# A scan over four chains: the first pair leads by three levels instead of five, and the tail of the second pair is rearranged

## The diff under test

- `LEAD` goes from 10 to 6. The order was 30 slots of three chains and 10 of two; it is now 18 of three (0, 1 and alternately 2 or 3), 16 of four, and 6 of two. Late slots: 31 to 39 before, 34 to 39 after.
- In late slots VectorE sums the second half of the tokens in two pieces of two lanes, and makes the new state of the slot before (`finish_late`) in place of GpSimd. ScalarE starts the root's guess right after the squares.
- The first pair's work beside the scan starts one position earlier relative to that pair's end, and takes four positions to its placing, not six. Its `modulate_wide` leaves the way to the gate: scale and shift of the second layernorm are applied to the transposed rows as they leave PSUM (`mod_t`), and the rows to be scattered get them separately.
- The second pair uses the same `turn` and `apply` operations: the residual x is added in PSUM by a product with the identity, and variance and normalisation run on VectorE, the inverse root on GpSimd. Its first q·v is put one position earlier, on VectorE.
- The fetch of the first pair's results is put at expert step 22 of the second pair, not 30; their store at 33, not 34.

```diff
-    LEAD = 10
+    LEAD = 6
-    FETCH_AT, STORE_AT = 30, 34
+    FETCH_AT, STORE_AT = 22, 33
...
             else:
 
+                put(at - 1, "qv_own", b0)
+                put(at - 1, "turn", "qv", b0)
                 put(at, "finish_own", b1)
                 put(at, "qv_own", b1)
-                put(at, "proj", b0)
-                put(at, "proj_out", b0)
-                put(at, "proj", b1)
-                put(at, "residual", b0)
-                put(at, "squares", b0)
-                put(at, "proj_out", b1)
-                put(at, "variance", b0)
+                put(at, "apply", "proj", b0)
+                put(at, "centre", b0)
+                put(at, "variance_own", b0)
                 put(at, "inverse_power", b0)
-                put(at, "residual", b1)
-                put(at, "modulate_pool", b0)
-                put(at, "steps", 2)
-                put(at, "squares", b1)
-                put(at, "variance", b1)
+                put(at, "steps", 1)
+                put(at, "turn", "qv", b1)
+                put(at, "steps", 1)
+                put(at, "apply", "proj", b1)
+                put(at, "centre", b1)
+                put(at, "variance_own", b1)
+                put(at, "normalise_own", b0)
                 put(at, "inverse_power", b1)
-                put(at, "modulate", b1)
-                put(at, "shift", b0)
-                put(at, "shift_own", b1)
                 put(at, "steps", 3)
-                put(at, "gate", b0)
+                put(at, "turn", "h2", b0)
+                put(at, "modulate_wide", b0)
+                put(at, "normalise_own", b1)
                 put(at, "steps", 1)
-                put(at, "gate", b1)
+                put(at, "apply", "gate", b0)
                 put(at, "steps", 1)
+                put(at, "turn", "h2", b1)
+                put(at, "modulate_wide", b1)
+                put(at, "steps", 1)
+                put(at, "apply", "gate", b1)
                 put(at, "choose", pair)
...
                 run_beside(n, {"scatter_early": scatter})
-                if 1 <= n < STAGES:
+                if 1 <= n <= LAST_EARLY + 1:
                     finish(n - 1)
+                run_beside(n, {"qv": qv})
...
+                    nc.scalar.activation(h_t[:], ps_v[:], ACT.Identity, scale=mod_t[:, 1, b:b + 1],
+                                         bias=mod_t[:, 0, b:b + 1]).then_inc(v_free, 1)
...
+            def finish_late(n):
+
+                b, level = order[n]
+                dve.wait_ge(own_scaled, n + 1)
+                for half, ready in ((0, late_half_ready), (1, late_state_ready)):
+                    at = slice(half * J // 2, (half + 1) * J // 2)
+                    tt(q_sb[:, b, at], left[:, n % LEFTS, at], z[:, n % 2, at], ALU.add).then_inc(ready, 1)
...
                 if late:
-                    sum_half(n, 1)
+                    if scattering:
+                        sum_half(n, 1, slice(0, 2))
+                    sum_half(n, 1, slice(2, LANES))
+                    soften(n)
                 elif n < STAGES:
                     k = weights_of_mix(n)
                 if 1 <= n <= STAGES:
                     inverse_of_root(n - 1)
                     scale(n - 1)
                 if late:
-                    soften(n)
+                    finish_late(n - 1)
                     k = weights_of_mix(n)
```

More of the change, by code:

```diff
@@ L85, in waits_for_neighbour, with sums_until @@
         return before(n) == n - 2 and n >= 2
-    def nth(k):
-        return k + 1 if k < B else k - 1
+    def sums_until(n):
+        return sum(3 if waits_for_neighbour(m) else 2 for m in range(n + 1))
+    FIRST_LATE = next(n for n in range(STAGES) if waits_for_neighbour(n))
+    LAST_EARLY = FIRST_LATE - 2
+    assert all(waits_for_neighbour(n) for n in range(FIRST_LATE, STAGES))
     SA, CA, GA, SB, CB, GB = range(6)
@@ L280, in adaln_block @@
         refined, last_state_ready = sem("refined"), sem("last_state_ready")
-        spread_parts, wide_root_ready, normal_parts, wide_scaled = (
-            [sem(f"{n}{b}") for b in range(2)] for n in ("spread_parts", "wide_root_ready", "normal_parts", "wide_scaled"))
+        late_half_ready, late_state_ready = sem("late_half_ready"), sem("late_state_ready")
+        mod_t_ready, h2_scaled = sem("mod_t_ready"), sem("h2_scaled")
+        spread_parts, wide_root_ready, normal_parts = (
+            [sem(f"{n}{b}") for b in range(B)] for n in ("spread_parts", "wide_root_ready", "normal_parts"))
         lead_ready, second_exp, chosen_ready, place_ready, weight_ready, back_row_ready = (
@@ L314, in adaln_block @@
             at = order.index((b1, LEVELS - 1)) + 1
-            put(at - 1, "qv", b0)
             if pair < PAIRS - 1:
-                put(at, "turn", "qv", b0)
+                put(at - 1, "qv", b0)
+                put(at - 1, "turn", "qv", b0)
                 put(at, "qv", b1)
[L319 to L334, removed]
+                put(at, "apply", "proj", b0)
+                put(at, "spread", b0)
+                put(at, "turn", "qv", b1)
+                put(at, "normalise", b0)
+                put(at + 1, "apply", "proj", b1)
+                put(at + 1, "spread", b1)
+                put(at + 1, "turn", "h2", b0)
+                put(at + 1, "normalise", b1)
+                put(at + 1, "modulate_wide", b0)
+                put(at + 2, "apply", "gate", b0)
+                put(at + 2, "turn", "h2", b1)
+                put(at + 2, "modulate_wide", b1)
+                put(at + 3, "apply", "gate", b1)
+                put(at + 3, "choose", pair)
+                put(at + 3, "count", pair)
+                placed = at + 4
                 put(placed, "second_exp", pair)
@@ L448, in adaln_block @@
             for kind, *of in beside.get(n, ()):
[L449 to L454, removed]
+                if kind == "apply":
+                    t_use["apply", *of] = 2 * len(t_use) + T_EARLY
+                    h_users.append((("turn", TURNED[of[0]], of[1]), ("apply", *of)))
+                if kind == "turn":
+                    v_use["turn", *of] = len(v_use) + V_EARLY
                 if kind == "count":
@@ L493, in right_count, with state_of, half_of @@
             return 16 * sum(len(rows_of(order[m][1])) for m in range(n % LEFTS, n + 1, LEFTS) if 1 << order[m][1] >= J)
+        def state_of(n):
+            return (state_ready, n + 1) if n <= LAST_EARLY else (late_state_ready, n - LAST_EARLY)
+        def half_of(n):
+            return (half_ready, n + 1) if n <= LAST_EARLY else (late_half_ready, n - LAST_EARLY)
         def chunk_blocks(q):
@@ L573, in _ @@
                 dst, src, mid = left[:, into], q_sb[:, b], J // 2
-                ready = max(before(n) + 1, n - LEFTS + 1)
                 if level == 0:
                     sp.wait_ge(v_free, v_use["q", b] + 1)
+                if n >= LEFTS:
+                    sp.wait_ge(*state_of(n - LEFTS))
                 if d < J:
-                    if ready > 0:
-                        sp.wait_ge(state_ready, ready)
+                    if level > 0:
+                        sp.wait_ge(*state_of(before(n)))
                     sp.dma_start(dst[:, d:J], src[:, 0:J - d]).then_inc(left_in[into], 16)
@@ L687, in qv @@
             def qv(b):
-                pool.wait_ge(state_ready, order.index((b, LEVELS - 1)) + 1)
+                pool.wait_ge(*state_of(order.index((b, LEVELS - 1))))
                 tt(q_sb[:, b], q_sb[:, b], v_sb[:, b], ALU.mult).then_inc(qv_ready[b], 1)
[L691 to L696, removed]
             tag_count = [5]
@@ new lines, in inverse_power @@
+                steps = iter(range(1, 6))
+                tt(st[:, 3], st[:, 1], minus_half[:], ALU.pow).then_inc(wide_root_ready[b], 1)
+                pool.wait_ge(wide_root_ready[b], next(steps))
+                tt(st[:, 5], st[:, 3], st[:, 3], ALU.mult).then_inc(wide_root_ready[b], 1)
+                pool.wait_ge(wide_root_ready[b], next(steps))
+                tt(st[:, 6], st[:, 5], st[:, 1], ALU.mult).then_inc(wide_root_ready[b], 1)
+                pool.wait_ge(wide_root_ready[b], next(steps))
@@ new lines, in inverse_power @@
+                nc.gpsimd.tensor_scalar(st[:, 6], st[:, 6], -0.5, 1.5, ALU.mult, ALU.add).then_inc(wide_root_ready[b], 1)
+                pool.wait_ge(wide_root_ready[b], next(steps))
+                tt(st[:, 7], st[:, 6], st[:, 3], ALU.mult).then_inc(wide_root_ready[b], 1)
+            def modulate_wide(b):
+                s = b % 2
+                pool.wait_ge(normal_parts[b], J if b < 2 else 1)
+                if b >= 2:
+                    pool.wait_ge(scattered[b - 2], 16 * 2 * J)
+                into = h2[:, s * J:(s + 1) * J, 0:C]
+                tt(into, v_sb[:, b], mod[:, b, CB:CB + 1, :].to_broadcast([P, J, C]), ALU.mult).then_inc(h2_scaled, 1)
+                pool.wait_ge(h2_scaled, b + 1)
+                tt(into, into, mod[:, b, SB:SB + 1, :].to_broadcast([P, J, C]), ALU.add).then_inc(h2_ready[b], 1)
```

(145 more changed lines are left out.)

71 lines of the change are left out of this document (22 added, 49 removed).

## The computation

```python
h = _layernorm(x) * (1 + ca) + sa
W = polar factor of W_scan_raw
q, v = h @ W_up.T, h @ W_v.T
for d in (1, 2, 4, ..., 512):                      # 10 levels of a parallel scan
    left = concat([identity] * d, q[:, :-d])       # q shifted by d tokens
    q = combine(left, q)
# combine: 4 lanes of 32; vv = (left + q) @ W; scores = left_l . q_m * 32**-0.5;
#          z = softmax(scores) @ vv; z = rms_norm(z) / (1 + lane); return left + z
x = x + ga * ((q * v) @ W_proj.T)
h = _layernorm(x) * (1 + cb) + sb
x = x + gb * moe(h)                                # 8 experts of 128x512x128, the best 2 of each token
```

## Where the time went without the edit

| what | value |
|---|---|
| median of 3 executions | 864.04 us (856.74 to 864.11) |
| the profiled execution: its own time | 863.82 us |
| the profiled execution: span | 862.0 us |
| busy: PE, DVE, POOL, ACT | 696.1, 593.3, 676.3, 284.3 us |
| mean granted TensorE clock | 0.906 of full speed |

### Its profile

The page is one execution under the profiler, slowest core; times in us unless marked ns, Lnnn a source line. Parts: engine busy times, 40 slices in busy tenths (PEclk is TensorE's granted clock), DMA queues, the critical chain, the costliest instruction groups (busy, mean ns, idle before and its releaser), DMA issues. The chain is left out here.

```text
span 862.0 us, 12171 instructions
## 1 busy us (share of the span) xinstructions
PE 696.1 (81%) x3918; PEld 518.5 (60%) x3918; DVE 593.3 (69%) x865; ACT 284.3 (33%) x750; POOL 676.3 (78%) x538
## 2 busy tenths in 40 slices
PE   5769998888888889889879868657753799999980
PEld 3557765655565555455455546434433799999970
DVE  6666899989999999999997767997563540000033
ACT  3332322222222222232224632111122466656640
POOL 6898599988899988988997787779983737777751
PEclk9889999989999998898998878987896799999996
DMA  9910011011011111111110000112114247777774
GB/s 277 201 40 26 25 50 49 24 49 50 27 48 49 36 38 49 44 30 50 36 38 27 25 27 25 35 33 63 36 34 117 76 127 229 209 235 229 215 258 157
DMA packets 56516, 73.15 MB, mean 85 GB/s; under 512 B 7156, under 2 KB 32804, under 8 KB 56456
## 3 DMA queue, kind: packets, MB, share of 16 engines
q1 hardware_dynamic: 50728, 62.76, 25.8%
q0 software_dynamic: 4544, 9.38, 3.1%
q10 hardware_dynamic: 1184, 0.24, 0.1%
HBM read 34.72 MB, written 16.66 MB: 60 GB/s over the span
## 5 line engine op out<-in xcount | busy, mean ns | idle before, releaser
L1150 PE MATMUL ps_h<-terms,eye 128*128 128x512 f32 x480 | 258.6, 696 | 91.4 <-DVE terms L1557 91.4
L1150 PEld LDWEIGHTS ps_h<-terms,eye 128*128 128x128 f32 x480 | 102.2, 224 | 220.9 <-issue 210.4
L676 POOL TENSOR_TENSOR prod<-left,keys 128x768 f32<-128x768 f32 x124 | 222.4, 1818 | 8.3 <-POOL keys L644 4.3
L685 POOL TENSOR_TENSOR q_sb<-left,z 128x512 f32<-128x512 f32 x78 | 97.3, 1270 | 62.0 <-DVE z L1533 61.9
L1557 DVE TENSOR_TENSOR terms<-att,ps_v 128x1024 f32<-128x1024 f32 x120 | 138.9, 1212 | 0.6 <-DVE att L1546 0.2
L949 ACT ACTIVATE z_sq<-ps_h 128x512 f32<-128x512 f32 x80 | 47.7, 597 | 273.3 <-PE ps_h L1150 273.3
L737 POOL DMA_INDIRECT back_y<-prod,back_row x78 | 76.5, 981 | 40.8 <-ACT prod L1059 22.0
L1490 DVE TENSOR_REDUCE score<-prod 128x48 f32<-128x1536 f32 x62 | 105.7, 1744 | 1.6 <-POOL prod L676 1.6
L1709 DVE TENSOR_TENSOR v_sb<-v_sb,q_sb 128x1024 f32<-128x1024 f32 x4 | 4.9, 1229 | 136.7 <-DMA q_sb<-back_y 136.7
L1276 PE MATMUL ps_h<-rows_t,w_now 128*128 128x128 f32 x624 | 85.3, 281 | 4.2 <-DMA w_now<-in_L_ffn_w_dram 4.2
L1287 PE MATMUL ps_y<-w_sb,hid_t 128*128 x624 | 85.3, 281 | 2.9 <-ACT prod L1059 2.4
(11 more groups left out here) (239 smaller groups left out, 1003.0 us busy)
## 6 DMA issues: line engine op xcount, KB each, us to landing
w_now<-in_L_ffn_w_dram SPq DMA_DIRECT2D x78, 256.0 KB
left<-q_sb SPq DMA_DIRECT2D x36, 224.0 KB
prod<-sorted_h SPq DMA_DIRECT2D x18, 260.0 KB, 3.7
sorted_h<-terms SPq DMA_DIRECT2D x2, 1300.0 KB, 19.8
sorted_h<-terms SPq DMA_DIRECT2D x2, 1235.0 KB, 18.2
x_sb<-in_L_attn_x_dram SPq DMA_DIRECT2D x4, 512.0 KB, 6.4
v_sb<-back_y SPq DMA_DIRECT2D x4, 512.0 KB, 5.3
q_sb<-back_y SPq DMA_DIRECT2D x4, 512.0 KB, 6.1
```

Source lines behind the costliest of these rows:

```text
L676: tt(prod[:, n % 2, :, l], l4[:, :, l:l + 1, :].to_broadcast([P, J, KEYS, HD]), keys[:], ALU.mult).then_inc(pool_prod, 1)
L685: tt(q_sb[:, b, at], left[:, n % LEFTS, at], z[:, n % 2, at], ALU.add).then_inc(ready, 1)
L1150: last = nc.tensor.matmul(ps_h[:, half], eye[:], terms[:, half * J // 2:(half + 1) * J // 2, :, m], start=(m == 0), stop=(m == KEYS - 1))
```

## Expected

The prediction took the scan to set the end before the change and TensorE's expert steps after it. Gains of 18 + 7 + 4 = 29 us, less some 3 for crowding, gave about 26 us: 838 us, range 824 to 853.

## Timing with the edit

The kernel now needs 1.2% less time.

The kernel after took 852.77 us (median of 4, 852.15 to 856.27) against 863.95 us before: a ratio of 0.9881, 95% interval 0.9853 to 0.9909. That is 11.2 us less where 26 were forecast.

What follows compares the result with a forecast made beforehand.

Steps and rivals of the forecast that it cites:

- the stated range: Whole kernel: 824 to 853 us around a predicted 838; faster by over 1% given 0.92.
- three slots fall from 19.1 to 13.1 us: 18 less: Scan: with a lead of three levels only six slots are late, so three slots get faster, 18 us less.
- the scan sets the end before the change: Kernel before: the scan was taken to set the end; after the change, TensorE's expert steps.
- the first pair's rows are loaded later, but they were not first in TensorE's order: Behind the scan: 17 scatters kept, not 12, rows some 6 us later; first expert product stood behind TensorE's projections.
- some 3 us lost where the wide work now crowds two four-chain slots: Scan: wide work beside two four-chain slots takes some 3 us off the forecast gain.
- about 1 to 1.5 us less for each late slot: Six late slots: VectorE takes the final addition and sums the second half in two pieces, about 7 us less.
- the wait behind the fetch should move, not vanish: Wait of 8.78 us for weights behind the first pair's fetch moves with the earlier fetch: 0 to -3 us.
- 4 us less net behind the scan: Behind the scan: q·v freed from scatters, residual added in PSUM, one normalisation pass less before the gate: 4 us less.
- The forecast way to slower: Between the pairs: 17 scatters and expert steps delay the second pair's placing; TensorE runs dry by 35 us, about 873 us.

## Afterwards

### Why the prediction missed

**The main cause.** The time fell by 11.2 us and not by 26 because the scan's last slot did not set the end: the first pair's last scatter did. Every expert step of the first pair waits until all of that pair's rows are scattered, and from the first expert product to the end it is 194 to 197 us in every kernel that was run. The chain of work that ended last shows it (start, duration, what). In the kernel before it runs through the scatters (`sorted_h`) and the q·v behind them, not through the last scaling at 646.18:

```profile
652.52 0.98 POOL sorted_h L724
...
653.53 2.36 POOL q_sb L689
...
655.93 1.97 PE ps_t L1107 x8
```

In the kernel after it runs through the scatters again:

```profile
649.20 2.48 DMA sorted_h<-h,row
...
657.30 1.57 PE ps_h L1265 x8
```

And in the kernel after with half of these scatters left out, through the last scaling:

```profile
640.69 1.24 DVE z L1502
...
645.69 0.89 PE ps_h L1267 x8
```

With the lead of three levels alone, put into the kernel before, the scan's last scaling came 18.6 us earlier (627.57 for 646.18 us), the last scatter 1.9 us earlier (650.60 for 652.52), and the kernel took 864.54 us: nothing was won. With half of the first pair's scatters left out of that same kernel it took 848.75 us, 15.8 less, though its scan ended no sooner. That 852.77 us still lies inside the stated range, 0.2 us from its upper end, is luck: the scan's part of the gain was mostly not there, and what came instead came from another term.

**Forecast: three slots fall from 19.1 to 13.1 us: 18 less.** This term of the scan was right in the kernel with the lead alone: 18.6 us. The step that failed is the one ahead of it, that the scan sets the end before the change; there the first pair's scatters did. A pair that leads by three levels also ends later: with the lead alone its placing ended 34.6 us later (606.76 for 572.21), and 32 scatters of about 1.28 us then stand behind it. What the lead took from the second pair's tail it took from the time that hid the first pair's scatters.

**Forecast: the first pair's rows are loaded later, but they were not first in TensorE's order.** This was wrong, and the trace of before already told against it. TensorE's projections ahead of the first expert product waited for a q·v that GpSimd ran at 653.53 us, behind the last scatter at 652.52. What was read as an order on TensorE was a queue on GpSimd. In the kernel after, q·v is freed from that queue, and TensorE waits 11.55 us for the scattered rows themselves. With half of the first pair's scatters left out, the kernel after took 840.38 us, 12.4 less, and the first expert product then followed the scan's last scaling by 4.8 us.

**Where the 11.2 us came from.** From the rest of the change, not from the lead. With all of it but the lead, which stayed at five levels, the kernel took 850.34 us, 13.1 less than the 863.43 us of the kernel before beside it. The scan ended where it did before (646.51 us for 646.18), but the first pair was placed 30 us sooner (542.42 for 572.21), its last scatter came 18.3 us sooner (634.25), and the first expert product 16.6 sooner (651.34). The lead then moved the last scaling 5.9 us forward and the last scatter 15.0 us back, across each other. In the kernel after the first expert product came 10.7 us sooner than before (657.30 for 667.98): 3.3 because the last scatter did, and 7.4 because from that scatter to that product it is 8.1 us where it was 15.5, with the third chain's q·v out of GpSimd's queue. From that product to the end it is 3.2 us more than before, so these two executions differ by 7.5 us in span. Which of the change's other parts did how much was not tried.

**Forecast: some 3 us lost where the wide work now crowds two four-chain slots.** This was much too small: the scan, forecast to end some 22 us sooner (18 + 7 - 3), ended 5.6 us sooner. With the first pair's own work put behind the scan, the last scaling of the kernel after came at 610.92 us, 29.7 us sooner; with the lead of five levels the same comparison gives 13.4 (646.51 - 633.16). Both differences hold TensorE's clock as well: with three levels it was granted at 0.76 on average from 515 to 600 us with that work beside the slots, and at 0.90 from 520 to 580 with it behind them; with five levels it was 0.88 and 0.89 beside and 0.76 and 0.81 behind. The worst slot is a four-chain one, 22.86 us where it takes 12.72 alone. The kernel after in that slot, timeline of all engines:

```profile
492.42 3.47 DVE L1524 TENSOR_TENSOR terms<-att,ps_v 128x1024 f32<-128x1024 f32 x3
...
494.53 2.07 PE L1123 MATMUL ps_t<-eye_and,q_sb 128*128 128x128 f32 x8 [2.57 <-ACT stat L994]
...
499.66 7.85 PE L1146 MATMUL ps_h<-terms,eye 128*128 128x512 f32 x12
...
508.19 1.23 DVE L1470 TENSOR_REDUCE ps_y<-z_sq 128x32 f32<-128x1024 f32 x1 [4.54 <-ACT z_sq L959]
...
509.40 3.17 ACT L1020 ACTIVATE v_sb<-x_sb,stat 128x128 f32<-128x128 f32 x8
...
512.48 0.30 ACT L1069 ACTIVATE expo<-shifted 128x128 f32<-128x128 f32 x1
...
512.81 0.29 DVE L1509 TENSOR_REDUCE total<-expo 128x32 f32<-128x128 f32 x1 [3.16 <-ACT expo L1069]
...
515.45 2.50 POOL L702 TENSOR_TENSOR q_sb<-left,z 128x512 f32<-128x512 f32 x2 [14.42 <-DVE z L1500]
```

TensorE could have begun to add the slot's terms when the first third was there, near 493.6 us (492.42 and a third of 3.47). But the next slot's transposes stand ahead of them in TensorE's order of instructions. These waited 2.57 us, until 494.53, for the PSUM bank (the memory that TensorE writes) out of which ScalarE was still taking the first pair's projection. They then took 5.2 us, where they took 2.8 with that work behind the scan: the granted clock was 0.53 from 494 to 500 us, near the lower level of 1.2 GHz, after that wait. So the adding began at 499.66. ScalarE then did eight pieces of the first pair's normalisation before the slot's exponential, and VectorE waited 4.54 and 3.16 us. Whether four positions in place of six make it worse was not tried alone.

**Forecast: about 1 to 1.5 us less for each late slot.** This held where nothing else crowds the slot: late slots with five scatters each took 16.77 us in the kernel with everything but the lead, against 17.33 to 18.57 before. It was counted for all six slots, and three of them had the first pair's work beside them.

**Forecast: the wait behind the fetch should move, not vanish.** It did: 9.08 us at 797.42 where it was 8.78 us at 821.46.

**Forecast: 4 us less net behind the scan.** From the last scaling to the end it is 213.9 us (854.5 - 640.60) where it was 215.8 (862.0 - 646.18): 1.9 less. But this hides what the change frees there. With everything but the lead it is 200.0 us (846.5 - 646.51), 15.8 less, since the scatters then end ahead of the scan. It is this term, forecast at 4, that carries the gain, and in the kernel after the scatters hold most of it back. The forecast way to slower, TensorE running dry between the pairs by 35 us, did not come: its longest wait from 660 to 800 us is 5.47 us.

### What to carry to other kernels

Before a stage is shortened, ask what else its end waits for: list the last event of each path into the next stage (here the scan's last scaling and the first pair's last scatter) and count the gain only down to the next of them. Work that is laid beside a stage is not free because the engines have idle time on average; it costs what it delays behind it in an engine's order, and a change that moves it moves that cost too. Where an engine waits for an operation of another engine, look at what that operation stood behind before calling it the order of the program.

### What was not expected of the hardware

Two of VectorE's small operations in the second pair's choice took 3.02 and 2.23 us where the same operations took 0.29 in the kernel before. Timeline of the kernel after, VectorE and GpSimd:

```profile
683.90 3.02 DVE L1601 TENSOR_TENSOR is_top<-logit,top 128x128 f32<-128x128 f32 x1
684.41 2.35 POOL L776 TENSOR_TENSOR h<-v_sb,mod 128x1024 f32<-128x1024 f32 x1
...
686.84 2.20 POOL L778 TENSOR_TENSOR h<-h,mod 128x1024 f32<-128x1024 f32 x1
686.96 2.23 DVE L1607 TENSOR_TENSOR is_top<-is_top,early_first 128x128 f32<-128x128 f32 x1
...
689.23 0.29 DVE L1610 TENSOR_REDUCE first<-is_top 128x16 f32<-128x128 f32 x1
...
690.30 0.79 PE L1237 MATMUL ps_v<-chosen,upper 128*128 128x128 f32 x2 [5.47 <-DVE chosen L1620]
```

Each of the two lies beside one of the `modulate_wide` operations of GpSimd that the change put there, and ends some 0.15 us behind it (the first began 0.5 us ahead of it, by the record); TensorE waited 5.47 us for the choice. The Trainium skill, in "GPSIMD Engine Reference", section "1. Specifications", names GpSimd's SBUF interfaces as shared with VectorE, with contention for VectorE's instructions that have two SBUF inputs. The trace agrees: both slow operations read two SBUF tensors, and the scan's 68 sums, with one input, took 1741 to 1754 ns while GpSimd formed products. The reduction at 689.23 tells nothing, as GpSimd's operation had ended when it began. The same pair of durations stood in the run with the lead of five levels (3.02 and 2.23). The chain that ended last in the kernel after runs through both, but no run took this collision away alone, so what it costs the whole is not shown.
